# A new order of steps in the attention iteration, with score steps on two bank pairs

## The diff under test

The order is now one list. Score steps 0 to 3 come near the beginning, with steps 1 and 3 on banks 2 and 3 and the others on 4 and 5 (before, all were on 4 and 5). The expert selection (`top`) and the mix come before score step 4, the projections come mostly in twos, and `stats` and `normalize` stand after the third `values` step and not at the end. Turns without a front keep all scores on banks 4 and 5. The places of the delta-rule pieces in the last iteration are named anew, and the first jobs of the second pass are listed in the order in which they are issued.

```diff
-BETWEEN = {0: ["v", "mT1", "blocks"], 1: ["xT", "aT"], 2: ["low", "gate", "pv0"], 3: [("qk", 0), "omix1"],
-           4: [("qk", 2)], 5: [("shift", 1), ("qk", 4)], 6: [("shift", 3), ("qk", 6)], 7: [("shift", 5), ("qk", 7), "vmix0"], 8: [("shift", 7)]}
-AFTER = {2: [("top", 0), "omix0", "pv1", ("top", 1)], 3: [("top", 2), ("qk", 1)],
-         4: [("shift", 0), ("top", 3), "mix", "res", ("qk", 3)],
-         5: [("shift", 2), "pvT", ("qk", 5)], 6: ["mT0", ("shift", 4)],
-         7: [("shift", 6), "vmix1"], 8: ["vmix2", "vmix3", "stats", "denT", "weights", "normalize"]}
...
-FFN_ORDER = []
-for k in range(9):
-    if k < 8:
-        FFN_ORDER.append(("attend", ("scores", k)))
-    FFN_ORDER += [(STAGE_OF.get(what, "front"), what) for what in BETWEEN.get(k, ())]
-    if k and k % 2 == 0:
-        FFN_ORDER.append(("attend", ("values", k // 2 - 1)))
-    FFN_ORDER += [(STAGE_OF.get(what, "front"), what) for what in AFTER.get(k, ())]
+ATTEND_STEPS = [("scores", 0), "v", "mT1", "blocks", ("scores", 1), "xT", ("scores", 2), "low", "aT", "gate", "pv0", ("scores", 3),
+                ("values", 0), ("top", 0), "pv1", "pvT", ("top", 1), "omix0", ("top", 2), ("qk", 0), ("qk", 1), ("values", 1),
+                ("top", 3), "mix", ("scores", 4), ("shift", 0), "omix1", ("scores", 5), ("shift", 1), ("qk", 2), ("qk", 3), "res",
+                ("values", 2), "stats", "normalize", ("scores", 6), ("shift", 2), ("qk", 4), ("scores", 7), ("shift", 3), ("qk", 5),
+                "vmix0", ("qk", 6), "mT0", ("shift", 4), ("qk", 7), ("shift", 5), ("values", 3), ("shift", 6), "vmix1", ("shift", 7),
+                "vmix2", "denT", "weights", "vmix3"]
+FFN_ORDER = [(STAGE_OF.get(what, "attend" if what[0] in ("scores", "values") else "front"), what) for what in ATTEND_STEPS]
...
     elif name == "scores":
-        FFN_BANKS[what] = [(f"ST{c}{t}", 4 + t) for t in range(NT)]
+        FFN_BANKS[what] = [(f"ST{c}{a}", (2 if c in (1, 3) else 4) + a) for a in range(2)]
...
+def without_side_banks(jobs):
+
+    return [(name, 4 + b % 2 if name[0:2] == "ST" else b) for name, b in jobs]
...
-LAST_ATTENTION = parts(FFN_ORDER, [(("scores", 0), [("pre", "stats")]), (("scores", 1), [("pre", "normalize")]), (("values", 0), [("pre", "xT")]),
...
+LAST_ATTENTION = parts(FFN_ORDER, [(("scores", 0), [("pre", "stats")]), (("scores", 1), [("pre", "normalize")]), (("scores", 2), [("pre", "xT")]),
...
-            phase = [Jobs([job for job in ffn_jobs(("front",)) if job[0] not in early], base, 1)]
+            first = ffn_jobs(("front",))
+            if early:
+                first = []
+                for taken in [taken for _, taken in LAST_SCAN] + [FRONT_REST]:
+                    first += [job for stage, what in FFN_ORDER if stage == "front" and what in taken for job in FFN_BANKS.get(what, ())]
+            phase = [Jobs(first, base, 1)]
...
-                phase.append(Jobs(ffn_jobs(stages), phase[-1].end, times))
+                jobs = ffn_jobs(stages)
+                phase.append(Jobs(jobs if early or "front" in stages else without_side_banks(jobs), phase[-1].end, times))
```

More of the change, by code:

```diff
@@ new lines @@
+LAST_ATTENTION = parts(FFN_ORDER, [(("scores", 0), [("pre", "stats")]), (("scores", 1), [("pre", "normalize")]), (("scores", 2), [("pre", "xT")]),
+                                   (("scores", 3), [("pre", "conv3"), ("pre", "conv2")]), (("values", 0), [("pre", "conv1"), ("pre", "conv0")]),
+                                   ("omix0", [("pre", "silu")]), (("values", 1), [("pre", "proj0"), ("pre", "proj1"), ("front", "norms")]),
+                                   (("scores", 4), [("front", "beta"), ("front", "keys"), ("front", "gates"), ("next", "stats")]),
+                                   (("scores", 5), [("front", "tq"), ("next", "normalize")]), ("res", [("front", "gram00"), ("front", "gram01"), ("next", "xT")]),
+                                   (("values", 2), [("front", "gram02"), ("front", "gram03"), ("front", "X0_0"), ("next", "conv3"), ("next", "conv2")]),
+                                   (("scores", 6), [("front", "gram10"), ("front", "gram11"), ("next", "conv1"), ("next", "conv0")]),
+                                   (("scores", 7), [("front", "gram12"), ("front", "gram13"), ("next", "silu")]),
```

## The computation

```python
def _L0_ffn_ref(x, Wq, Wk, Wv, Ws, Wd, Wo):
    H, DH, E, K = (16, 64, 8, 2)
    q = jnp.einsum('btc,hdc->bhtd', x, Wq)
    k = jnp.einsum('btc,hdc->bhtd', x, Wk)
    w, sel = jax.lax.top_k(jnp.einsum('btc,hec->bthe', x, Ws), K)
    mix_v = jnp.einsum('bthk,bthke->bthe', jax.nn.sigmoid(w), jax.nn.one_hot(sel, E))
    v = jnp.einsum('bthe,bted->bhtd', mix_v, jnp.einsum('btc,edc->bted', x, Wv))
    probs = jax.nn.softmax(jnp.einsum('bhid,bhjd->bhij', q * DH ** -0.5, k), axis=-1)
    attn = jnp.einsum('bhij,bhjd->bihd', probs, v)
    _, sel_o = jax.lax.top_k(jnp.einsum('btc,hec->bthe', x, Wd), K)
    mask_o = jax.nn.one_hot(sel_o, E).sum(axis=3)
    return jnp.einsum('bthe,bthd,efd->bthf', mask_o, attn, Wo).sum(axis=2)

x = x + 0.5 * ffn(layernorm(x)); x = x + delta(layernorm(x)); x = x + 0.5 * ffn(layernorm(x))
```

## Baseline

| | before |
|---|---|
| median of 3 runs | 1123.98 us (1123.8 to 1147.74) |
| the profiled execution | 1127.63 us |
| its span | 1125.9 us |
| mean granted TensorE clock | 0.946 |
| busy: PE / DVE / ACT / POOL | 969.7 / 712.6 / 524.5 / 253.8 us |
| chain that ended last | PE 63%, DVE 20%, ACT 9%, issue 6%, POOL 2% |

### Its profile

How to read it: one execution, slowest core, us unless ns; L and a number is a source line. 1 busy time by engine, 2 the same in 40 slices (tenths; PEclk the granted TensorE clock), 3 DMA queues, 4 the chain that set the end, 5 groups by cost and what they waited for, 6 DMA issues and landing times.

```text
span 1125.9 us, 33868 instructions
## 1 busy us (share of the span) xinstructions
PE 969.7 (86%) x14666; PEld 753.4 (67%) x14666; DVE 712.6 (63%) x1441; ACT 524.5 (47%) x1104; POOL 253.8 (23%) x243
## 2 busy tenths in 40 slices
PE   4779998999899887899999988879988988998984
PEld 2557767676676765777777766656767676676763
DVE  4766766667777656566556546566776678767721
ACT  3244555546455554333333333155554645555452
POOL 7301321212232122211111100211321223222111
PEclk9698999999999999899999989599999999999996
DMA  5010101001010100000000001010101101010101
GB/s 119 10 20 6 20 6 20 12 15 23 8 21 7 20 7 6 2 3 3 3 3 3 3 2 21 1 20 6 21 8 18 20 8 24 7 20 10 18 6 43
DMA packets 46257, 16.73 MB, mean 15 GB/s; under 512 B 36768, under 2 KB 46112, under 8 KB 46112
## 3 DMA queue, kind: packets, MB, share of 16 engines
q1 hardware_dynamic: 45296, 14.19, 6.5%
q10 hardware_dynamic: 816, 0.39, 0.1%
HBM read 3.04 MB, written 1.05 MB: 4 GB/s over the span
## 4 chain that ended last, share of the span: by engine, by line
PE 63%; DVE 20%; ACT 9%; issue 6%; POOL 2%; DMA 0%; SPq 0%; POOLq 0%; DVEq 0%; ACTq 0%
PE bank L1251 10%; PE bank L1406 8%; DVE negm L910 7%; PE bank L1233 7%; PE bank L1292 5%; PE bank L1222 5%; PE bank L1256 5%; ACT PT L1024 4%; PE bank L1213 4%; ACT yT L1091 2%; DVE qkl L904 2%; PE bank L1215 2%; PE bank L1214 2%; PE bank L1201 2%; PE bank L1235 2%
## 5 line engine op out<-in xcount | busy, mean ns | idle before, releaser
L910 DVE TENSOR_REDUCE negm<-bank 128x2 f32<-128x512 f32 x256 | 164.7, 685 | 97.7 <-PE bank L1222 96.7
L1024 ACT ACTIVATE PT<-bank 128x512 f32<-128x512 f32 x256 | 139.1, 595 | 102.3 <-PE bank L1235 102.3
L674 POOL TENSOR_TENSOR bdv<-mixT,own_half 128x512 f32<-128x512 f32 x64 | 83.8, 1345 | 254.4 <-DVE mixT L899 254.4
L1037 ACT ACTIVATE qkh<-bank 128x512 fp32r<-128x512 f32 x128 | 76.9, 601 | 134.2 <-PE bank L1215 133.8
L904 DVE TENSOR_TENSOR qkl<-bank,qkh 128x512 fp32r<-128x512 f32 x128 | 87.8, 687 | 70.3 <-ACT qkh L1037 69.7
L1251 PE MATMUL bank<-PT,v 128*32 128x256 f32 x2048 | 128.0, 390 | 1.3 <-ACT PT L1024 1.3
L681 POOL TENSOR_TENSOR bdo<-maskP,own 128x512 f32<-128x512 f32 x64 | 93.6, 1497 | 153.2 <-DMA maskP<-maskT 153.2
L1030 ACT ACTIVATE attn<-bank 128x256 f32<-128x256 f32 x128 | 69.9, 652 | 93.1 <-PE bank L1251 93.1
L1251 PEld LDWEIGHTS bank<-PT,v 128*32 128x32 f32 x2048 | 89.9, 167 | 30.4 <-issue 14.6
L1213 PE MATMUL bank<-xTh,Wh 128*128 128x256 f32 x256 | 89.4, 349 | 23.0 <-DVE qkl L904 11.8
L1222 PE MATMUL bank<-qkh 64*128 64x256 f32 x512 | 67.4, 338 | 37.8 <-DVE negm L910 37.8
(11 more groups left out here) (213 smaller groups left out, 1870.3 us busy)
## 6 DMA issues: line engine op xcount, KB each, us to landing
pvT<-pv SPq DMA_DIRECT2D x256, 32.0 KB
maskP<-maskT SPq DMA_DIRECT2D x64, 32.0 KB, 1.9
x<-L_attn_hidden_states SPq DMA_DIRECT2D x1, 896.0 KB, 8.7
out<-x SPq DMA_DIRECT2D x1, 896.0 KB, 4.8
bdv<-L_ffn_Wq SPq DMA_DIRECT2D x1, 512.0 KB, 4.6
bdv<-L_ffn_Wk SPq DMA_DIRECT2D x1, 512.0 KB, 6.9
bdv<-L_ffn_Wv ACTq DMA_DIRECT2D x1, 256.0 KB, 5.6
bdv<-L_ffn_Wo SPq DMA_DIRECT2D x1, 256.0 KB, 7.4
```

Source lines behind the costliest of these rows:

```text
L910: dve.tensor_reduce(negm[:, :, DH * (h % 2) + h // 2], bank[b][:, :].rearrange("p (n j) -> p n j", n=NT), X, ALU.max, negate=True).then_in ...
L1024: act.activation(PT[:, slot + a, :, :], read(f"ST{c}{a}")[:, :].rearrange("p (t i) -> p t i", t=NT), ACT.Exp, scale=DH ** -0.5).then_inc(f ...
```

## Measured

Change in run time: -1.5%.

| | before | after |
|---|---|---|
| median | 1125.12 us | 1106.76 us |
| ratio, 95% interval | | 0.985 (0.9813 to 0.9887) |
| span of the profiled execution | 1125.9 us | 1105.3 us |
| mean granted TensorE clock | 0.946 | 0.958 |

What follows compares the result with a forecast made beforehand. TensorE was taken to set the pace at 48.46 us per iteration, 4.7 us of it waits; with 2.1 left and 0.6 new, 2.0 saved over some 14 iterations gives 28 us, 1124.0 to 1096 us, 8 in 10 between 1076 and 1121.

Steps and rivals of the forecast that it cites:

- the 28 us over 14 iterations: Both feed-forward passes: 2.0 us saved in each of some 14 full iterations, from 1124.0 to 1096 us.
- the 1.75 us of waits for exponentials: Second and third score steps: idle 0.89 and 0.86 us go with banks 2 and 3; about 0.5 us returns.
- the projection's wait of 0.94 us: Projection waiting for a bank VectorE frees after selection, mix and residual: most of 0.94 us goes with the earlier selection.
- the row maxima's waits halve from 1.8 us: Row-maximum steps waiting for VectorE, 1.8 us per iteration: spread among score steps and value mixes, they wait half as much.
- 2.1 us of wait left and 0.6 of new ones: Steady iteration: of 4.7 us of TensorE waits 2.1 stay, 0.6 us of new ones allowed, 2.0 us saved.
- qk7 and shift 5: Last projection and a row-maximum step, still close together: they keep about 0.9 us of wait.
- The fourth projection with the residual product: qk3 with the residual, in each steady iteration: keeps about 0.7 us of wait.
- the merged last iteration, the delta part and the tail stay as they are: Outside the steady iterations: these three parts should not change.
- The feared way to the other side: Iteration start: VectorE's early jobs make qk0 and qk1 hold side banks; 2 us longer iteration, 1152 us; over 2% slower 0.08.
- The likeliest case: Whole kernel: faster by over 2%, chance 0.55; within 2% had 0.37.

Runs made afterwards that it cites:

- the first experiments: The group of four experiments beside which the kernel before was timed again, at 1128.79 us (1120.39 to 1141.21).
- pairs undone: The new order with the second projection moved behind the second values step and the mix, the residual product behind the third values step: 1107.38 us, ratio to before 0.984.

## Looking back

### Why the forecast of 1096 us was near and its sum was not

The main cause, in the runs: the change contains two parts that help and a rest that hurts. Iterations are compared at full clock, that is, without a stretch at granted clock 0.5 in them. With score steps 1 and 3 on banks 2 and 3 alone such an iteration fell from 48.45 to 46.85 us, with the last selection part and the mix moved up alone to 47.10, with both, in the old order, to 45.50, and the kernel to 1071.6 us (ratio 0.949). The whole change has 47.8 us and 1106.8 us: its other rearrangements cost 2.3 us in every iteration, and 9.5 us in the merged last one of the first pass (46.3 against 36.9 us between the starts of GpSimd's `bdo` builds). That the whole still came near the forecast is in good part luck: 0.65 us instead of 2.0 was saved per iteration, about 9 of the 28 us over 14 iterations, and a higher clock made up for as much again.

- That the 1.75 us of waits for exponentials go and 0.5 us comes back before the gate product: right. Alone the bank pairs brought 1.60 us in the old order and again 1.60 in the new one (49.4 without them, 47.8 with them); 0.2 us came back, and in the new order 0.2 us of waits for exponentials stayed. This kernel hands each bank on only when its reader is done, so two steps on the same banks wait for the exponentials between them. The Trainium skill, page "PSUM — Partial Sum Buffer", section "PSUM bank collisions raise a hardware error", asks for a semaphore guard by bank and quadrant, with the guard by bank as its simple version. The trace shows this guard at work: in the kernel before, the score step at 310.06 us began 0.15 us after the end of the exponentials that started at 308.83 and took 1.08.
- That the projection's wait of 0.94 us behind VectorE's selection, mix and residual goes: right. With the selection moved up alone it went, and 0.3 us of the row maxima's with it.
- That the row maxima's waits halve from 1.8 us: right, 0.7 were left.
- 2.1 us of wait left and 0.6 of new ones, so 2.0 us saved per iteration: these terms missed. Left were 2.8 us and new were 1.5, 4.3 in all, and 0.65 us was saved. The 2.1 adds up as 0.5 + 0.9 + 0.7, with one 0.9 both for the half of the row maxima and for the last projection with the row-maximum step behind it (qk7 and shift 5). They were two: the row maxima kept 0.70 (0.31 of it at shift 5), and qk7 waited 0.76 more. The fourth projection with the residual product, put at 0.7, had 0.97. Not foreseen were the second projection behind the four copies of yT (0.80), qk6 behind the low part of qk5 (0.33) and the last value mix behind the copy of the one before it (0.37). In each of these three only one TensorE step (qk0, the first value mix, the turning of the sums) stood between the waiting step and the job before it on its bank.
- That the merged last iteration, the delta part and the tail stay as they are: wrong. From its first score step to the first step of the delta inverse the merged iteration took 4.4 us more (41.7 to 46.2). Its clock was 0.85 in place of 0.92, one transpose waited 2.1 us for the delta layer's keys and one `values` step 1.7 us for exponentials. The new order, with the places it gives the delta pieces, is what all long ones share: between equal marks the four kernels in the old order took 36.9 to 38.2 us there and the four in the new order 44.8 to 46.3. Keeping its scores on one bank pair does not do it alone, as the old order with both parts does the same. Which step does it was not tried apart. The stretch from this iteration to the first mark of the second pass, with the delta part, became 5.2 us shorter, the rest behind the ten iterations 1.8 us shorter; no run tells why.
- The feared way to the other side, small jobs queueing behind the first two projections at a 2 us longer iteration, did not come: `omix1` has no wait among those of an iteration. But the new order without the bank pairs was slower than the kernel before, 49.4 against 48.45 us and 1.25% in all.
- The clock was not in the sum, and it brought what the waits did not. Of 14.5 us in ten iterations of both passes about 6 are waits and 8 to 9 are falls to 1.2 GHz that no longer come. Without them some 10 us would have been measured in place of 18.4, an estimate from these two profiled executions, against 28 forecast. Other executions point the same way: beside the first experiments the kernel before had two at a mean clock of 0.955 and 0.954, near the 0.952 to 0.958 of the kernel after, and took 1120.6 and 1120.4 us, 14 us more than 1106.8; its others had 0.942 to 0.953. The likeliest case, faster by over 2%, did not come: it is 1.5%.

Repairing the new order wait by wait gained little. With the paired projection and the residual product moved back apart, 1.8 us of waits went and an iteration fell by only 0.2 us (47.6), because 1.2 us of waits for the row maxima came in, 0.83 of it behind VectorE's statistics, which hold 0.81 us idle for GpSimd. With the crowded end spread out, 1.4 us went and 0.4 us was gained (47.4), because the row-maximum step shift 6 then waited 1.2 us. So of the 2.3 us that the rest of the order costs, two places were tried and gave back 0.6 us if their gains add; how it divides over the other steps stays open.

Why the clock falls in some iterations stays open. In the kernel before it fell near 158 us, at the second of two waits of 0.89 and 0.87 us, but the iteration from 875.54 to 923.98 us has the same waits and kept 1.00. Nor do the falls follow the sum of the waits. In the ten iterations, with 5.0 us of waits each there were falls in six places (before), with 5.9 in three (the new order without bank pairs), with 4.1 in two (the end spread out), with 3.7 in three (early selection alone), with 4.3 (after), 3.8 (pairs undone) and 2.2 (both parts in the old order) none, but with 3.4 (bank pairs alone) in five. These are counts from one profiled execution of each kernel, and executions of one kernel differ: the mean granted clock of the kernel before ranged from 0.938 to 0.955 over its executions, that of the kernel after from 0.952 to 0.958. The Trainium skill, page "TensorE: Matmul & The Clock Gate", Part 1, says that the chip sets this clock by how busy TensorE has been recently, half or full and nothing between. The two levels (granted clock 0.5 and 1.00) and the fall at 158 us behind two waits agree with that; that two like iterations differ, the traces show and do not explain.

### What to carry to other kernels

Test the parts of a reordering one at a time against the old order: here two small edits are worth 5.1%, and the full rewrite that holds both keeps 1.5%. When an order is judged by hand, take for each step the job ahead of it on its bank, add that job's reader and whatever stands in front of it in the reader's own queue, and compare with what the producer has to do meanwhile; removing one wait may only let the producer reach the next one sooner, as in both repairs here (0.2 us gained of 1.8, 0.4 of 1.4). In a pipeline whose last iteration is merged with other work, count that iteration by itself: here it alone took 8.8 us more than before between equal marks (37.5 to 46.3).

### What the runs showed of the hardware

In the kernel before, iterations with the same steps and the same 5.0 us of waits ran in 48.45 or 51.3 us, with the granted clock (1.00 or 0.94) as the only difference seen and TensorE 2.85 us longer busy. Two neighbours:

```profile
210.88:262.17 51.29, 46.34 (x615) 35.81 (x615) 34.13 (x60) 26.65 (x53) 11.49 (x9) 0.94 0.08 15
262.17:310.62 48.45, 43.49 (x613) 33.45 (x611) 35.29 (x60) 26.69 (x53) 12.02 (x9) 1.00 0.08 15
```

One fall in an iteration cost 1.5 us (49.9 us from 833.59 to 883.49); a mean of the granted clock over a long stretch (0.97) hides this, and short windows show it. Whether a change of TensorE's waits removes falls could not be told from the waits here, so only full-clock iterations compare an order with an order.
